# One gated activation function in place of sigmoid and product, and a preparing stage merged into the projections

## The diff under test

The stage `prepare` is gone: its loads, splits and constants now stand in `project`'s block, with the first x chunk's load ahead of the weights', and the zeroing of `guard` behind GpSimd's last chunk. The projections' stage no longer waits for its stores; `find_maxima` does, behind the first loads, for which it waits for chunk 0 alone. Buffers are declared in another order, so that those loaded early do not lie over ones in use. The rows of ones are copied by GpSimd instead of SyncE, and the first team's `guard` rows are loaded by ScalarE at the end of `find_maxima`'s second block instead of at the start of attention's. In `experts`, ScalarE computes `Gelu_apprx_sigmoid`, g * sigmoid(1.702 g), where it computed the sigmoid, and VectorE's product behind it is gone.

```diff
-            prepare(nc, ident, power, minus_one, heads_of, wqkv, wo, gw, w_attn, w_gate, guard)
-            project(nc, ident, power, minus_one, heads_of, norms, wqkv, x_ch, qk_parts, v_scr)
+            qk_stored, v_stored = weights.sem2("qk_stored"), weights.sem2("v_stored")
+            project(nc, ident, power, minus_one, heads_of, norms, wqkv, wo, gw, w_attn, w_gate, guard, x_ch,
+                    qk_parts, v_scr, qk_stored, v_stored)
...
-def prepare(nc, ident, power, minus_one, heads_of, wqkv, wo, gw, w_attn, w_gate, guard):
...
+                def load_weights(which):
+                    for m in which:
+                        sp.dma_start(raw[:, m], w_attn[m]).then_inc(loaded[m], 16)
+
                 def step(at):
                     n, s = at(0)
                     if not at(-1):
                         load(0, 0)
+                        load_weights(range(3))
                         load(0, 1)
                         load(1, 0)
+                        load_weights(range(3, 4))
+                        sp.dma_start(gw[:], w_gate).then_inc(loaded[4], 16)
                     if at(3):
                         load(*at(3))
 
...
-                for s in range(2):
-                    sp.wait_ge(qk_stored[s], NCH // 2 * 64)
-                    sp.wait_ge(v_stored[s], NCH // 2 * 16)
+                sp.wait_ge(loaded[4], 16)
...
+                def zero_guard():
+                    rows = B * H
+                    pool.dma_start(guard.rearrange("b q h g (i t) -> (b q h) (g i) t", i=2),
+                                   bcast(zeros[0:rows, :], 1, [rows, 2 * GUARD, SEQ // 2])).then_inc(zeroed, 16)
+
                 def step(n, s, nxt, prv):
                     inverse_roots(nc, pool, power, s, mv, std, rstd, mv_done, mv_seen, std_done, rstd_done, n)
                     offsets(nc, pool, minus_one, s, mv, negated, rstd, shift, negated_done, rstd_done, shift_done, n)
+                    if nxt is None:
+                        zero_guard()
 
                 in_pairs(pool, NCH, step)
+                pool.wait_ge(zeroed, 16)
 
...
                     if prv is None:
+                        pe.wait_ge(made, 4)
+                        pe.wait_ge(iz, 5)
                         turn(0, 0)
+                        pe.wait_ge(cut_lo, 3)
...
+                def cut_weights(which):
+                    for m in which:
+                        whole, cut = parts[m]
+                        act.wait_ge(loaded[m], 16)
+                        nc.scalar.activation(cut[0], whole, ACT.Copy).then_inc(cut_hi, 1)
+
                 def step(n, s, nxt, prv):
                     if prv is None:
+                        cut_weights(range(3))
                         normalize(0, 0)
                         hi(0, 0)
+                        cut_weights(range(3, 4))
                     if nxt is not None:
                         normalize(*nxt)
                     act.wait_ge(qk_stored[s], n * 64)
...
+                def cut_weights(which):
+                    for m in which:
+                        whole, cut = parts[m]
+                        dve.wait_ge(cut_hi, m + 1)
+                        V.tensor_tensor(cut[1], whole, cut[0].bitcast(F32), ALU.subtract).then_inc(cut_lo, 1)
+
                 def step(n, s, nxt, prv):
                     if prv is None:
                         measure(0, 0)
+                        cut_weights(range(3))
                         lo(0, 0)
                         measure(0, 1)
+                        cut_weights(range(3, 4))
                     if prv is not None:
...
+            if eng is nc.scalar:
+                load_first_guard(eng)
...
+                sp.wait_ge(qk_stored[0], 64)
+                sp.wait_ge(v_stored[0], 16)
                 load_queries(sp)
+                for s in range(2):
+                    sp.wait_ge(qk_stored[s], NCH // 2 * 64)
+                    sp.wait_ge(v_stored[s], NCH // 2 * 16)
 
             @block.scalar
             def _(act):
+                act.wait_ge(qk_stored[0], 64)
                 load_keys(act)
 
             @block.gpsimd
             def _(pool):
-                fill_ones(pool)
+                load_ones(pool)
...
+        va = ph.sb2("va", [P, SEQ // P, TEAM * VA_W])
+        prob = [ph.sb(f"prob{i}", [P, TEAM, CH]) for i in range(PBUFS)]
+        frac = ph.sb2("frac", [P, 2, CH])
+        poly = ph.sb2("poly", [P, 2, CH])
...
-        def load_ones(sp):
-            sp.wait_ge(ones_made, 1)
+        def load_ones(pool):
+            nc.gpsimd.memset(ones[:], 1.0).then_inc(ones_made, 1)
+            pool.wait_ge(ones_made, 1)
             for s in range(2):
                 for h in range(2):
                     to = h * STRIP + SROWS
-                    sp.dma_start(ks[s][to:to + GUARD].bitcast(F32).rearrange("r g (c t) -> r (g c) t", t=CH),
-                                 bcast(ones[:], 1, [GUARD, HALVES * BCH, CH])).then_inc(ones_set, 16)
+                    pool.dma_start(ks[s][to:to + GUARD].bitcast(F32).rearrange("r g (c t) -> r (g c) t", t=CH),
+                                   bcast(ones[:], 1, [GUARD, HALVES * BCH, CH])).then_inc(ones_set, 16)
 
         def load_queries(sp):
             load_parts(sp, 0, slice(0, 1), first[0], 0)
             load_values(sp, 0, slice(0, 1), first[0])
-            load_ones(sp)
 
         def load_keys(act):
             load_parts(act, 0, slice(0, 1), first[0], 1)
 
-        def fill_ones(pool):
-            nc.gpsimd.memset(ones[:], 1.0).then_inc(ones_made, 1)
-
-        find_maxima(nc, ident, norms, qk_parts, guard, load_queries, load_keys, fill_ones)
-
-        va = ph.sb2("va", [P, SEQ // P, TEAM * VA_W])
-        prob = [ph.sb(f"prob{i}", [P, TEAM, CH]) for i in range(PBUFS)]
+        def load_guard(eng, team):
+            s, b = team % 2, team // TEAMS
+            rows = guard[b, team % TEAMS].rearrange("(g h) r t -> h r g t", g=HALVES)
+            for h in range(2):
+                to = h * STRIP + SROWS
+                eng.dma_start(qs[s][to:to + GUARD].bitcast(F32), rows[h]).then_inc(loaded[s], 16)
+
+        def load_first_guard(act):
+            load_guard(act, 0)
+
+        find_maxima(nc, ident, norms, qk_parts, guard, qk_stored, v_stored, load_queries, load_keys, load_ones,
+                    load_first_guard)
+
         late_prob = ph.sb("late_prob", [P, TEAM, CH])
-        frac = ph.sb2("frac", [P, 2, CH])
-        poly = ph.sb2("poly", [P, 2, CH])
         osb = ph.sb2("osb", [P, CH])
         rden = ph.sb2("rden", [P, TPC * TEAM])
         cout = ph.sb2("cout", [P, TPC, TEAM * HD])
...
-                load_guard(act, 0)
...
                             act.wait_ge(g_cut[s], n + 1)
-                            nc.scalar.activation(sig[:, :, 0:cols], u[:, 0:KT, 0:cols], ACT.Sigmoid, scale=ALPHA).then_inc(sig_done[s], 1)
+                            nc.scalar.activation(gs[:, :, 0:cols], u[:, 0:KT, 0:cols], ACT.Gelu_apprx_sigmoid).then_inc(gs_done[s], 1)
...
-                            dve.wait_ge(sig_done[s], n + 1)
-                            V.tensor_tensor(sig[:, :, 0:cols], sig[:, :, 0:cols], u[:, 0:KT, 0:cols], ALU.mult).then_inc(gs_done[s], 1)
...
-                    V.scalar_tensor_tensor(a[:, :, 0:cols], u[:, KT:, 0:cols], 1.0, sig[:, :, 0:cols], ALU.add, ALU.mult).then_inc(a_done[s], 1)
+                    V.scalar_tensor_tensor(a[:, :, 0:cols], u[:, KT:, 0:cols], 1.0, gs[:, :, 0:cols], ALU.add, ALU.mult).then_inc(a_done[s], 1)
```

More of the change, by code:

```diff
@@ L22 @@
 EPS = 1e-5
-ALPHA, LIMIT = 1.702, 7.0
+LIMIT = 7.0
 Q_SLOTS = (0, 0, 1)
@@ L246, in load_out_first @@
                     sp.dma_start(out_cin[:], ctx_run[0]).then_inc(out_loaded, 16)
-                attend(nc, ident, norms, qk_parts, v_scr, guard, ctx_ch, rows_in, sums, load_out_first)
+                attend(nc, ident, norms, qk_parts, v_scr, guard, qk_stored, v_stored, ctx_ch, rows_in, sums, load_out_first)
                 with nc.psum_tensor("logits", [P, NT, E], F32) as logits:
@@ L372, in product, with project @@
     return last
-def project(nc, ident, power, minus_one, heads_of, norms, wqkv, x_ch, qk_parts, v_scr):
+def project(nc, ident, power, minus_one, heads_of, norms, wqkv, wo, gw, w_attn, w_gate, guard, x_ch, qk_parts, v_scr,
+            qk_stored, v_stored):
     with ExitStack() as ctx:
         ph = Phase(nc, ctx, "proj")
-        xin = ph.sb2("xin", [P, TPC, D])
+        made = ph.sem("constants_made")
+        iz = ph.sem("identity_zeroed")
+        loaded = [ph.sem(f"weight{m}_loaded") for m in range(5)]
+        cut_hi, cut_lo = ph.sem("weights_hi"), ph.sem("weights_lo")
+        zeroed = ph.sem("scratch_zeroed")
+        qk = ph.sb2("qk", [P, 2, 4, CH], F32R)
+        square = ph.sb("square", [P, 4, CH], BF16)
+        va = ph.sb2("va", [P, TEAMS, TPC, TEAM * HD])
         xn = ph.sb2("xn", [P, TPC, D])
@@ L388, in project @@
         xt = [[ph.sb(f"xt{s}_{h}", [P, KT, CH], F32R) for h in ("hi", "lo")] for s in range(2)]
```

(51 more changed lines are left out.)

## The computation

```python
# x: (4, 2048, 256); 16 heads of 16; 8 experts, top 2, and a shared expert
def attention(x):
    q, k, v = ((x @ w.T) split into heads for w in (w_q, w_k, w_v))
    scores = q @ k.T / sqrt(16)          # prefix of 196 tokens, causal behind it
    return merge(softmax(mask(scores)) @ v) @ w_o.T + b_o

def swiglu(h):
    g = minimum(h[..., ::2], 7.0)
    l = clip(h[..., 1::2], -7.0, 7.0)
    return g * sigmoid(1.702 * g) * (l + 1.0)

def ffn(x):
    scores = softmax(x @ gate_w.T)       # the two best of scores + gate_b
    routed = sum over the two of weight * (swiglu((x@w1.T+b1)*(x@w3.T+b3)) @ w2.T + b2)
    shared = swiglu((x@sw1.T+sb1)*(x@sw3.T+sb3)) @ sw2.T + sb2
    return routed + shared

x = x + layernorm(attention(layernorm(x)))
out = x + layernorm(ffn(layernorm(x)))
```

## Where the time went without the edit

| what | before |
|---|---|
| device time, median of 3 | 2312.86 us (2309.55 to 2316.68) |
| profiled execution, its own time | 2297.38 us |
| its span | 2295.6 us |
| busy: TensorE, VectorE, ScalarE, GpSimd | 2074.2, 1521.9, 1701.4, 645.4 us |
| stretch 0 to 30 us: TensorE busy | 5.21 us |
| stretch 90 to 150 us (projections): TensorE busy | 58.08 us |
| stretch 170 to 250 us (into attention): TensorE busy | 54.66 us |
| stretch 1800 to 2150 us (routed experts): TensorE, VectorE, ScalarE busy | 343.82, 315.15, 232.28 us |
| stretch 2150 to 2296 us (last chunks and output): TensorE, VectorE busy | 75.14, 105.20 us |
| GpSimd's issue of the load that zeroes `guard` | 0.83 us |
| ScalarE table loads in the kernel | 3, of 1.28 us each |

### One profiled run, no edit

How to read it: one execution, slowest core, us unless ns; L and a number is a source line. 1 busy time by engine, 2 the same in 40 slices (tenths; PEclk the granted TensorE clock), 3 DMA queues, 4 the chain that set the end, 5 groups by cost and what they waited for, 6 DMA issues and landing times. The chain is left out here.

```text
span 2295.6 us, 38125 instructions
## 1 busy us (share of the span) xinstructions
PE 2074.2 (90%) x14085; PEld 1267.4 (55%) x14085; DVE 1521.9 (66%) x2352; ACT 1701.4 (74%) x2162; POOL 645.4 (28%) x639
## 2 busy tenths in 40 slices
PE   5995999999999999999998794799999999999970
PEld 4783333333333333333332784688888888888860
DVE  4664255555555555555555896677789988998875
ACT  4663999999999999999997672433466666666645
POOL 1111000000000000000000451677345565555637
PEclk9997999999999999999999996899999999999995
DMA  5886655555444456555410682455567676677756
GB/s 184 307 290 194 139 104 105 105 102 90 73 87 87 90 100 105 105 102 75 58 37 21 220 272 108 164 179 173 193 194 208 179 179 176 173 182 178 175 167 254
DMA packets 162651, 340.50 MB, mean 148 GB/s; under 512 B 17768, under 2 KB 91624, under 8 KB 155176
## 3 DMA queue, kind: packets, MB, share of 16 engines
q1 hardware_dynamic: 130220, 284.42, 46.5%
q0 software_dynamic: 29936, 45.90, 10.7%
q10 hardware_dynamic: 2316, 7.80, 1.0%
HBM read 194.29 MB, written 143.62 MB: 147 GB/s over the span
## 5 line engine op out<-in xcount | busy, mean ns | idle before, releaser
L1108 ACT ACTIVATE att_prob<-att_scores 128x1024 f32<-128x1024 f32 (+2 forms) x1122 | 997.7, 1031 | 58.5 <-PE att_scores L1054 54.9
L1073 PE MATMUL att_out<-att_prob,att_va 128*32 128x512 f32 (+3 forms) x5000 | 576.5, 541 | 12.9 <-DVE att_prob L1140 12.9
L1054 PE MATMUL att_scores<-att_qs,att_ks 50*128 50x512 f32 (+3 forms) x2560 | 465.5, 430 | 21.2 <-DMA att_qs<-guard 17.1
L1054 PEld LDWEIGHTS att_scores<-att_qs,att_ks 50*128 50x128 f32 x2560 | 210.9, 185 | 492.5 <-ACT att_prob L1108 417.9
L1776 POOL DMA_INDIRECT sums<-moe_y,moe_token x142 | 290.9, 2048 | 265.5 <-ACT moe_y L2034 225.2
L1918 PE MATMUL moe_ps<-moe_xt_hi,moe_w_hi 128*128 128x512 f32 (+1 forms) x880 | 339.8, 386 | 10.1 <-ACT moe_h L2007 7.1
L1918 PE MATMUL moe_ps<-moe_xt_hi,moe_w_lo 128*128 128x512 f32 (+1 forms) x880 | 333.4, 379 | 0.0
L1918 PE MATMUL moe_ps<-moe_xt_lo,moe_w_hi 128*128 128x512 f32 (+1 forms) x880 | 331.9, 377 | 0.0
L1002 POOL DMA_DIRECT2D ctx_scr<-att_cout x64 | 55.1, 860 | 983.0 <-DVE att_cout L1190 944.1
L1140 DVE SCALAR_TENSOR_TENSOR att_prob<-att_prob,att_tri 128x512 f32<-128x512 f32 x224 | 144.8, 688 | 269.0 <-ACT att_prob L1108 269.0
L1073 PEld LDWEIGHTS att_out<-att_prob,att_va 128*32 128x32 f32 x5000 | 108.3, 108 | 186.3 <-issue 105.5
(11 more groups left out here) (259 smaller groups left out, 3257.5 us busy)
## 6 DMA issues: line engine op xcount, KB each, us to landing
qk_parts<-proj_qk SPq DMA_DIRECT2D x64, 512.0 KB, 4.2
keep_first_weights<-w_experts SPq DMA_DIRECT2D x22, 1412.0 KB, 6.6
moe_wraw<-w_experts SPq DMA_DIRECT2D x21, 1412.0 KB, 6.8
att_qs<-qk_parts SPq DMA_DIRECT2D x180, 128.0 KB
att_ks<-qk_parts SPq DMA_DIRECT2D x180, 128.0 KB
rows_in<-att_zeros SPq DMA_DIRECT2D x13, 1632.0 KB, 21.6
moe_rows<-rows_in SPq DMA_DIRECT2D x22, 544.0 KB, 3.8
proj_xin<-x SPq DMA_DIRECT2D x16, 512.0 KB, 3.8
```

The source lines that it names most:

```text
L1054: last = nc.tensor.matmul(pss[e % SBUFS][:, h, at:at + CH - q0], ks[s][rows, half, kt * P:(kt + 1) * P], qs[s][rows, half, c * CH + q0:(c ...
L1073: last = nc.tensor.matmul(pso[k % 2][strip, q0:], va[team % 2][:, kt, strip], probs_of(u)[:, h, at:at + CH - q0], start=(kt == 0), stop=(i ...
L1108: nc.scalar.activation(probs_of(u)[:, half * 2:half * 2 + 2, start:], pss[e % SBUFS][:, :, start:], ACT.Exp, scale=HD ** -0.5)\
```

## Expected

TensorE was taken as the bound behind the start and in the experts' stage. 11 us at the start, 5 us between projections and attention and 2 to 3 us in the experts made 18 to 19 us: 2294 us, range 2284 to 2304.

## Timing with the edit

Run time stayed within half a per cent, down by 0.38%.

| | before | after |
|---|---|---|
| device time, median of 5 runs each | 2312.86 us (2309.55 to 2316.68) | 2304.12 us (2302.70 to 2306.22) |
| ratio after / before | | 0.9962, 95% interval 0.9947 to 0.9976 |
| profiled execution: span | 2295.6 us | 2302.5 us |
| TensorE, VectorE busy | 2074.2, 1521.9 us | 2083.7, 1465.9 us |

The change makes the kernel 8.7 us faster (2312.86 - 2304.12), where 18.9 us were forecast (2312.86 - 2294); 2304.12 us lies just above the range.

What follows compares the result with a forecast made beforehand.

Steps and rivals of the forecast that it cites:

- The start: Before the projections: first x load asked for at about 0.8 us, chain ending near 15.5 us; 11 us counted in full.
- The ones: Between projections and attention: four copies leave SyncE's queue (3.48 us), estimated 4 us on GpSimd; perhaps 1.5 us back.
- The last stores: Between projections and attention: waiting for them costs up to 2 us before VectorE goes on at 199.29 us.
- The guard rows' earlier load: Before attention's first scores: could bring 4 us, held to 2 us by the second chunk's keys, issued after the barrier.
- The experts: Experts' stage: VectorE's product (60.1 us) goes, but TensorE sets the time; 2 to 3 us return.
- The feared reload of tables: Experts, ScalarE: table loads about twice a chunk, 141 us; half on the path gives 2365 us; slower given 0.03.
- a lead stays whole to the end: From the start to the kernel's end: gains were added, together 18 to 19 us, with no loss behind attention subtracted.

## Looking back

### Why the prediction was half right

**What made the kernel faster.** Mainly the merged preparing stage. With it and the other moved transfers, but the sigmoid and product as before, the kernel took 2304.76 us against 2311.66 us, 6.9 us less; with the gated function alone it took 2308.56 us, 3.1 us less. With both it is 8.7 us faster.

**What made the gain less than half of the forecast.** The copies of ones, moved to GpSimd's queue. With nothing changed but that SyncE and ScalarE issue two of the four each, behind their loads, the kernel took 2298.01 us, 14.8 us less than before and 6.1 us less than the kernel after the change. The intervals of the two just touch, but the traces show the difference in its place: 5.1 us where attention's next loads start (203.02 against 197.90 us), and 5.6 us at its first store and still at its last. It is the largest miss by far: some 6 of the 10.1 us that were missing (18.86 - 8.74).

**The start, counted as 11 us in full: right, at 10.4 us.** The prediction said that the first x load, no longer behind the preparing stage, would put the projections' first matmul near 15.5 us instead of 26.76. It runs at 16.36 us, and the lead is whole at the last chunk's norms (183.34 against 193.91 us). TensorE was the bound in between, as forecast.

**The ones, counted as a gain of 1.5 us: wrong, and this is the step that failed.** The prediction read that the copies occupied SyncE's queue for 3.48 us, put "about as long, estimated 4 us" for GpSimd, and saw a saving, because GpSimd's 4 us run beside SyncE's loads. The issue itself was even shorter, 2.34 us. But two things were left out. Next to GpSimd's copies SyncE's six loads took 6.72 us to issue, and 3.42 us once GpSimd issued none. And the block of code that holds them ended late: its barrier lets the engines go on only when GpSimd's drain is over, and that took 7.45 us, until 196.9 us, 0.2 us behind the landing of its last copy; SyncE waited 4.0 us for it. Where GpSimd issued no copies its drain took 0.65 us and SyncE waited 0.2 us. So the copies did not leave the path; they came back on it as a slower queue and as a wait, together 5.6 us at the first context store (219.97 against 214.33 us). An issue time was taken for the price of a transfer. The Trainium skill, "DMA: Bandwidth & Descriptors", section "Issuing engines are not separate DMA queues", says that DMAs from different engines interleave on the same 16 DMA engines, and that issuing from several of them saves only the sequencer's time. By that rule the move could bring at most the 3.5 us that SyncE's queue spent on the copies (an estimate from that row). The trace agrees that they share the engines (in the kernel after the change GpSimd's queue took 10.9% of their time from 185 to 198 us), and shows that such a move can also cost more than it saves.

**The last stores, counted as up to 2 us: 3 us.** The lead grew from 10.4 us at the first matmul to 13.6 us at VectorE's reduction behind the projections (185.48 against 199.07 us), against a repeated profile of the kernel before. That is 3 us, in a stage that no longer waits for its last stores.

**The guard rows' earlier load, held to 2 us because other loads stand behind the barrier: right in kind, too large.** With this load put back behind the barrier the first scores came 5.8 us later, but the first context store only 1.6 us later, of which 1.1 us stood there before the load, and the time was 2303.67 us, not measurably different. That leaves about 0.5 us.

**The experts, 2 to 3 us: right in kind, slightly low.** The product cost VectorE some 56 us in the kernel and lay almost wholly beside TensorE, which had 344 of 350 us busy. The same 40 instructions, from the last shared chunk through the routed ones, span 537.5 us before and 533.4 us after, and 533.0 us with nothing but the function changed; the timed runs of that kernel gave 3.1 us. The feared reload of tables did not come: ScalarE loads the function's table once in the stage, in 1.28 us. The function itself costs what the sigmoid did: in the stretch of 1800 to 2150 us both take 980 ns on average. The Trainium skill, "ScalarE: Activation LUTs", section "Step-by-step: what each stage is for", gives one rate for all functions and says that only the cost of switching table sets differs. The trace agrees for these two functions, with 980 ns for either.

**That a lead stays whole to the end, taken for granted: not so, a smaller miss.** The prediction added up what is gained in front of attention and took none of it off behind. After the change the lead over the repeated profile of before is 9.4 us at attention's first context store, but 6.5 us at the last one and 5.6 us in the first chunk of the experts. With the ones split it is 15.1, 12.1 and 9.9 us, and 12.8 us at the end. Half or more of the loss in attention comes at one place near 560 us, where the lead falls by 1.5 us after the change and by 1.8 us with the ones split. ScalarE's waits for TensorE's scores there, 500 to 700 us (total us, times, longest), in the repeated profile of before and in after:

```profile
ACT att_prob L1108 <- PE att_scores L1054: 6.1, 18, 0.9
```

```profile
ACT att_prob L1114 <- PE att_scores L1061: 7.0, 16, 1.8
```

The longest of them is 0.9 us in all three traces with the old stage, and 1.5 to 2.1 us in all five with the merged one. So something in the kernels with the merged stage holds TensorE up there that the gated function alone does not bring. Why was not isolated, and the stamps are of single executions.

**The trace that it rested on.** The profiled execution of before, 2297.38 us, lacks some 15 us that the repeated profile of the same kernel spends standing still in the shared expert's chunks (234.3 us for them instead of 219.3). It did not spoil the sum, which was taken off the timed median, but its span read against the span after would have called the change a loss of 7 us.

### What to carry to other kernels

Before a transfer is moved to another engine's queue, look at when it lands and what waits for that, not at how long its issue takes: here the issue on GpSimd was 2.34 us instead of 3.49 us on SyncE, and the kernel lost about 6 us against leaving the copies to SyncE and ScalarE. A barrier is such a waiter, also where no line of the kernel waits for the transfer. Work that stands in front of a stage's bound (a preparing stage of loads and constants) was worth nearly its full length, since its pieces fit into waits that existed anyway; a removed VectorE pass behind a busy TensorE was worth 3 to 4.5 us of its 56. And a stage that got shorter by less than it should is best compared with the kernel before at a few fixed points (first matmul, first reduction, first store), each lead written down: the point where the lead shrinks names the stretch to experiment on.

### What the runs showed of the hardware

**Three engines that issue at once.** Six loads of 64 KB took SyncE 2.69 us to issue in the kernel before, beside the same number on ScalarE's queue (2.78 us). In the kernel with the merged stage they took 3.42 us where SyncE and ScalarE issued the copies of ones, and 6.72 us where GpSimd issued them; ScalarE's went from 3.52 to 6.78 us. Most issues take some 0.45 us, and one each of SyncE's and ScalarE's took 3.6 to 3.7 us. That the DMA engines were taken up by small packets fits (529 packets under 512 bytes from 185 to 198 us against 248 with the ones split), but is argued.

**A GpSimd issue says little about its transfer.** The four copies count as 2.34 us busy, while the last of them took 8.6 us to land. The Trainium skill, "Perfetto Trace Analysis", section "DMA Instruction — SWDGE (GPSIMD)", says that the profiler ends such an instruction when its descriptors are written and not when the data has moved. By that rule the copies would be under way long behind 188.6 us, and the trace agrees, with the last one landing at 196.7 us.

**GpSimd's drain holds a block open.** It left the block only when its copies of ones had landed: its drain at the block's end took 7.3 to 8.0 us in four traces, each time until 0.2 us behind its last copy's landing, and 0.65 us where it had issued none. SyncE's drain in the same block took 0.007 us in the kernel after the change, with loads of its own still under way. No run here shows it for other transfers of GpSimd.

**Stalls in the shared expert's first chunks.** In the repeated profile of before and in the profiles of the changed kernels the first shared chunk takes 19 to 26 us and the next ones mostly 14 to 17, where the first profile of before has 14.6 each. The chain of waits, 1467 to 1500 us, in the repeated profile of before and then in after (start us, us, what):

```profile
1473.54 1.28 another core or an unknown queue
...
1474.86 11.53 another core or an unknown queue
```

```profile
1469.53 4.24 another core or an unknown queue
...
1474.48 8.54 another core or an unknown queue
```

It is not the change that makes them, since the unchanged kernel has them too: 12.8 us in the one, 12.8 us in the other. The chain names no engine, transfer or semaphore of the kernel for them. The Trainium skill, "Runtime: NRT & Kernel Launch", section "Instruction fetch mechanics", says that each engine's instruction memory is refilled by DMA and that a taken branch to a page outside it stalls the engine. By that rule these could be instruction fetches at the loop of chunks. But the DMA queues' rows (packets, MB, share of 16 engines) during the stop of the repeated profile of before, 1473.5 to 1486.5 us, hold none of an instruction queue, though the same trace has one such packet from 1500 to 1513 us:

```profile
q0 software_dynamic: 449, 1.28, 26.2%
q1 hardware_dynamic: 528, 0.52, 12.7%
```

The same holds for after, 1469.5 to 1483 us. That speaks against a fetch as the whole of it, and the cause stays open.
